# Feed-forward on the raw residual with centred weights, first norm's statistics in the fill, and other queue positions

### What does this kernel compute?

```python
h = tanh(concat(emb1[x // 128], emb2[x % 128]) @ W.T + b)          # 32 x 512 x 64
a = layernorm(h)                                                   # mean and variance over the 64 channels
wei = (a @ Wq)(a @ Wk).T / sqrt(32) + slope[head] * (s - t)        # 8 heads of 32, causal
h = h + softmax(wei) @ (a @ Wv) @ Wo + bo
h = h + layernorm(h) @ weight.T + bias
```

### What does the change do?

The second layer norm is no longer applied ahead of the feed-forward. The weights are centred over their input channels once, at set-up (`ffn_mean`), so that the raw residual may be multiplied; the product has two halves, residual times centred weights, and residual plus bias (identity and the bias row, with a row of ones in `ffn_in_t`). ScalarE copies the second half out of PSUM (`copy_sum`), and VectorE adds to it the first half times the reciprocal deviation (`scale_and_add`). The statistics of the first norm are taken for all rows in the fill, each row's behind a one-hot of the embedding; variance, deviation and shift follow in two parts, row 0 and rows 1 to 31. The max rows have one buffer for both groups in place of two. Nearly all places in the job lists differ. The order of GpSimd's jobs stays.

```diff
-PE_JOBS = [(-20, "x", 0), (-17, "qk", 0), (-17, "qk", 1), (-15, "qk", 2), (-10, "qk", 3), (11, "max", 0),
-           (13, "v", 0), (16, "v", 1), (21, "max", 1), (29, "mix", 0), (29, "mix", 1), (32, "mix", 2),
-           (33, "mix", 3), (38, "mix", 4), (39, "mix", 5), (42, "mix", 6), (44, "mix", 7), (47, "y", 0),
-           (54, "ft", 0), (57, "fo", 0)]
-ACT_JOBS = [(-26, "rsqrt1", 0), (-21.5, "apply1", 0), (-21.5, "apply1", 1), (-19.5, "x", 0), (-17, "qk", 0),
-            (-16, "qk", 1), (-13.5, "qk", 2), (-9, "qk", 3), (12.5, "max", 0), (14, "v", 0), (17, "v", 1),
-            (22, "max", 1), (35.5, "log", 0), (35.5, "norm", 0), (44, "log", 1), (44, "norm", 1),
-            (50, "rsqrt2", 0), (53, "apply2", 0), (53, "apply2", 1), (55, "ft", 0), (58.5, "fo", 0)]
-DVE_JOBS = [(-28, "bn1", 0), (-27, "moments1", 0), (-25, "shift1", 0), (-18.5, "x", 0), (-16.5, "qk", 0),
-            (-14.5, "qk", 1), (-12.5, "qk", 2), (-8.5, "qk", 3), (13, "max", 0), (22.5, "max", 1),
-            (22.5, "tails", 0), (26.5, "tails", 1), (31.5, "tails", 2), (37.5, "norm", 0), (38, "tails", 3),
-            (45.5, "norm", 1), (47.5, "y", 0), (47.5, "bn2", 0), (49.5, "moments2", 0), (51, "shift2", 0)]
-POOL_JOBS = [(21, "diagonals", 0), (22, "diagonals", 1), (23, "diagonals", 2), (37, "diagonals", 3),
-             (40, "h_bo", 0)]
+PE_JOBS = [(-19, "x", 0), (-16, "qk", 0), (-16, "qk", 1), (-14, "qk", 2), (-7, "qk", 3), (11, "max", 0),
+           (15, "v", 0), (17, "v", 1), (20, "max", 1), (30, "mix", 0), (30, "mix", 1), (30, "mix", 2),
+           (34, "mix", 3), (39, "mix", 4), (39, "mix", 5), (42, "mix", 6), (44, "mix", 7), (48, "y", 0),
+           (51, "ft", 0), (56, "fo", 0)]
+ACT_JOBS = [(-21, "apply1", 0), (-20, "apply1", 1), (-18.5, "x", 0), (-15, "qk", 0), (-15, "qk", 1),
+            (-12, "qk", 2), (-6.5, "qk", 3), (11, "max", 0), (15, "v", 0), (18, "v", 1), (21, "max", 1),
+            (34.5, "log", 0), (35.5, "norm", 0), (45, "log", 1), (45.5, "norm", 1), (52.5, "ft", 0),
+            (54, "rsqrt2", 0), (57.5, "fo", 0)]
+DVE_JOBS = [(-17.5, "x", 0), (-15, "qk", 0), (-15, "qk", 1), (-12.5, "qk", 2), (-5, "qk", 3), (12, "max", 0),
+            (22, "max", 1), (22.5, "tails", 0), (26.5, "tails", 1), (31.5, "tails", 2), (37.5, "norm", 0),
+            (38, "tails", 3), (47, "norm", 1), (48.5, "y", 0), (49.5, "bn2", 0), (51, "moments2", 0),
+            (58, "fo", 0)]
+POOL_JOBS = [(30, "diagonals", 0), (32, "diagonals", 1), (33, "diagonals", 2), (33, "diagonals", 3),
+             (47, "h_bo", 0)]
...
-                    act.activation(ffn_in_t[:], bank_of("ft")[:], ACT.Identity, bias=ffn_b_col[:, 0:1]).then_inc(ft_done, 1)
+                    act.copy(ffn_in_t[0:C, :], bank_of("ft")[0:C, :]).then_inc(ft_done, 1)
...
-                    act.copy(out_sb[:], bank_of("fo")[:, 0:T * C].rearrange("p (t c) -> p t c", t=T)).then_inc(out_ready, 1)
+                    act.copy(biased[:], bank_of("fo")[:].rearrange("p (t c) -> p t c", t=T)[:, :, C:2 * C]
+                             ).then_inc(sum_copied, 1)
...
+                    if row in FILL and r == RSQRT1_AT:
+                        rsqrt_first(FILL.index(row))
...
+            def one_hot_and_statistics(turn, i, r):
+
+                one_hot(turn, i, r)
+                b = TURN * turn + i
+                for n in range(1 if b == TURN else b - 2, b - 1):
+                    first_statistics(n)
...
+            def first_statistics(n):
+
+                for t in range(T):
+                    if t == 0:
+                        dve.wait_ge(h_done, n + 1)
+                    ins = dve.bn_stats(bn1[:, n * T + t, :], h_all[:, n, t, :])
+                ins.then_inc(bn1_done, 1)
...
+            def scale_and_add(row, d, _):
+                if row.has(d):
+                    n = row.b + d
+                    await_count(dve, out_stored, 16 * n)
+                    dve.wait_ge(rstd2_done, n + 1)
+                    dve.wait_ge(sum_copied, n + 1)
                     for t in range(T):
...
+                        ins = dve.scalar_tensor_tensor(out=out_sb[:, t, :], in0=bank_of("fo")[:, t * P:t * P + C],
+                                                       scalar=rstd2[:, t:t + 1], in1=biased[:, t, :],
+                                                       op0=ALU.mult, op1=ALU.add)
+                    ins.then_inc(out_ready, 1)
...
             def iteration(row):
                 for r in range(STEPS):
-                    embed_turns(row, r, one_hot)
+                    embed_turns(row, r, one_hot_and_statistics)
+                    if row in FILL and r == VARIANCE1_AT:
+                        for n in range(0, 1) if row is FILL[0] else range(BATCH - 2, BATCH):
+                            first_statistics(n)
+                        first_variance(FILL.index(row))
+                    if row in FILL and r == SHIFT1_AT:
+                        first_shift(FILL.index(row))
                     for d, name, c in jobs_at(DVE_JOBS, r):
                         work[name](row, d, c)
...
-                    pe.wait_ge(x2_ready, 2 * n + 2)
+                    pe.wait_ge(res_done, n + 1)
...
-                        ins = pe.matmul(bank_of("fo")[:, t * C:(t + 1) * C], ffn_in_t[:, t * P:(t + 1) * P],
+                        ins = pe.matmul(bank_of("fo")[:, t * P:(t + 1) * P], ffn_in_t[:, t * P:(t + 1) * P],
                                         ffn_rhs[:], start=True, stop=True)
...
+VARIANCE1_AT, RSQRT1_AT, SHIFT1_AT = 14, 14, 15
```

More of the change, by code:

```diff
@@ L100, in build @@
         x2 = sb("x2", [P, T, 2, C])
-        ffn_in = sb("ffn_in", [P, T, 2, C])
-        ffn_in_t = sb("ffn_in_t", [P, SEQ])
+        ffn_in = sb("ffn_in", [P, T, C])
+        ffn_in_t = sb("ffn_in_t", [C + 1, SEQ])
         h_bo = sb("h_bo", [P, T, C])
@@ L106, in build @@
         inv_sum = sb("inv_sum", [P, SEQ])
+        biased = sb("biased", [P, T, C])
         out_sb = sb("out_sb", [P, T, C])
@@ L110, in build @@
         wo_sb = sb("wo_sb", [P, GROUPS, C])
-        ffn_rhs = sb("ffn_rhs", [P, C])
+        ffn_rhs = sb("ffn_rhs", [C + 1, 2 * C])
         bo_bc = sb("bo_bc", [P, C])
-        ffn_b_col = sb("ffn_b_col", [P, 1])
+        ffn_mean = sb("ffn_mean", [C, 1])
         tok_b_bc = sb("tok_b_bc", [P, C])
@@ L121, in build @@
         unused = sb("unused", [P, 2, SEQ], BF16)
-        nm_high = [sb(f"nm_high{g}", [HG * T, P], F32R) for g in range(GROUPS)]
-        nm_low = [sb(f"nm_low{g}", [HG * T, P], F32R) for g in range(GROUPS)]
-        bn1 = sb("bn1", [P, T, 6])
+        nm_high = sb("nm_high", [HG * T, P], F32R)
+        nm_low = sb("nm_low", [HG * T, P], F32R)
         bn2 = sb("bn2", [P, T, 6])
-        mv1 = sb("mv1", [P, T, 2])
         mv2 = sb("mv2", [P, T, 2])
-        logv = sb("logv", [P, 2, T])
-        rstd1 = sb("rstd1", [P, T])
+        logv = sb("logv", [P, T])
+        rstd1 = sb("rstd1", [P, BATCH * T])
         rstd2 = sb("rstd2", [P, T])
-        shift1 = sb("shift1", [P, T])
-        shift2 = sb("shift2", [P, T])
+        shift1 = sb("shift1", [P, BATCH * T])
         tabs = sb("tabs", [P, 2, 3, C], BF16)
@@ L155, in build @@
                      .rearrange("p (e n) -> p e n", e=2)]
+        bn1 = probs[:, 1, 1, 2:4, :].rearrange("p k n -> p (k n)")[:, 0:BATCH * T * 6].rearrange("p (t s) -> p t s", s=6)
+        mean_sum, mean_gap, var1, logv1 = (probs[:, 1, 1, 4, i * BATCH * T:(i + 1) * BATCH * T] for i in range(4))
         onehot = [probs[:, 1, 1, i, :].bitcast(BF16).rearrange("p (e n) -> p e n", e=2) for i in range(2)]
@@ L218, in build @@
         fo_ready = sem("fo_ready")
+        sum_copied = sem("sum_copied")
         out_ready = sem("out_ready")
@@ L221, in build @@
         bn1_done = sem("bn1_done")
-        mv1_done = sem("mv1_done")
+        part1_done = sem("part1_done")
+        var1_done = sem("var1_done")
         log1_done = sem("log1_done")
@@ L260, in weight_bank, with norm_part @@
             return (-1, r + STEPS - LAG) if r < LAG else (0, r - LAG)
+        def norm_part(n):
+            return [first <= n < last for first, last in NORM_PARTS].index(True)
         def jobs_at(jobs, at):
@@ L352, in load_max_rows @@
                     sp.wait_ge(nm_row, 2 * n + g + 1)
-                    for part, rows in enumerate((nm_high[g], nm_low[g])):
+                    for part, rows in enumerate((nm_high, nm_low)):
                         sp.dma_start(stack[row.par(d)][ALIBI_ROWS + part:ALIBI_ROWS + part + 1, 0, g * HG:(g + 1) * HG,
@@ L521, in copy_max_rows @@
                     n = row.b + d
-                    await_count(act, nm_loaded[g], 16 * 2 * n)
+                    await_count(act, nm_loaded[1 - g], 16 * 2 * (n + g))
                     act.wait_ge(nmt_ready, 2 * n + g + 1)
-                    act.mul(nm_high[g][:], bank_of("max", g)[0:HG * T, 0:P], -1.0).then_inc(nm_high_done, 1)
+                    act.mul(nm_high[:], bank_of("max", g)[0:HG * T, 0:P], -1.0).then_inc(nm_high_done, 1)
             def log_sums(row, d, g):
```

(102 more changed lines are left out.)

8 lines of the change are left out of this document (3 added, 5 removed).

### What does the profiler show before the change?

The page is one execution under the profiler, slowest core; times in us unless marked ns, Lnnn a source line. Parts: engine busy times, 40 slices in busy tenths (PEclk is TensorE's granted clock), DMA queues, the critical chain, the costliest instruction groups (busy, mean ns, idle before and its releaser), DMA issues.

```text
span 945.0 us, 22944 instructions
## 1 busy us (share of the span) xinstructions
PE 870.4 (92%) x7495; PEld 614.6 (65%) x7495; DVE 721.5 (76%) x3008; ACT 695.0 (74%) x1540; POOL 694.4 (73%) x839
## 2 busy tenths in 40 slices
PE   3758999999999999999999999999999999999984
PEld 2656666666666666666666666666667666666653
DVE  4437888888888888888888788888888888887652
ACT  3333777777887887777788788777778878877563
POOL 7100988888888888888888888878888888888750
PEclk9875999999999999999999999999999999999897
DMA  5755555555556655556455655555655565555300
GB/s 164 259 108 129 123 119 119 133 130 135 119 119 140 138 127 119 119 133 141 111 131 120 138 133 129 120 117 137 141 117 119 123 142 133 119 125 120 72 8 12
DMA packets 86719, 116.72 MB, mean 124 GB/s; under 512 B 32773, under 2 KB 36421, under 8 KB 85829
## 3 DMA queue, kind: packets, MB, share of 16 engines
q1 hardware_dynamic: 86600, 115.26, 52.0%
HBM read 9.09 MB, written 4.26 MB: 14 GB/s over the span
## 4 chain that ended last, share of the span: by engine, by line
PE 80%; ACT 7%; DVE 4%; DMA 4%; SPq 3%; issue 2%; ACTq 0%; DVEq 0%
PE m_bank L850 18%; PE o_bank L885 18%; PE s_bank L868 17%; PE b_bank L950 6%; PE l_bank L898 6%; PE b_bank L969 3%; PE a_bank L930 3%; ACT inv_sum L539 2%; ACT log_sum L531 2%; SPq L364 2%; ACT probs L491 2%; DVE unused L680 2%; PE a_bank L919 2%; PE a_bank L920 2%; PE a_bank L908 2%
## 5 line engine op out<-in xcount | busy, mean ns | idle before, releaser
L680 DVE CUSTOM_DVE_ANT_0 unused<-m_bank,causal 128x512 bf16<-128x512 f32 (+3 forms) x1024 | 460.5, 485 | 135.9 <-PE m_bank L850 126.3
L491 ACT ACTIVATE probs<-s_bank 128x512 f32<-128x512 f32 x640 | 369.4, 596 | 79.3 <-PE s_bank L868 78.8
L419 POOL TENSOR_SCALAR_AFFINE_SELECT probs<-probs 128x640 f32<-128x640 f32 (+2 forms) x384 | 173.7, 485 | 196.6 <-ACT probs L491 196.3
L850 PE MATMUL m_bank<-stack 98*128 98x512 f32 (+3 forms) x1024 | 300.1, 356 | 10.7 <-DMA stack<-stack 8.6
L868 PE MATMUL s_bank<-stack 100*128 100x512 f32 (+3 forms) x1024 | 273.7, 329 | 25.4 <-ACT probs L491 22.1
L850 PEld LDWEIGHTS m_bank<-stack 98*128 98x128 f32 x1024 | 177.9, 194 | 141.5 <-issue 116.4
L303 POOL TENSOR_TENSOR tail<-probs 128x768 f32<-128x768 f32 x124 | 227.6, 1836 | 10.3
L868 PEld LDWEIGHTS s_bank<-stack 100*128 100x128 f32 x1024 | 184.8, 191 | 56.0 <-issue 26.5
L885 PE MATMUL o_bank<-probs,values 128*32 128x512 f32 (+3 forms) x2048 | 192.1, 448 | 2.0 <-DVE mixed L719 2.0
L306 POOL TENSOR_TENSOR tail<-tail,probs 128x512 f32<-128x512 f32 x124 | 158.9, 1282 | 9.7
L309 POOL TENSOR_TENSOR tail<-tail,probs 128x256 f32<-128x256 f32 x124 | 91.1, 735 | 9.7
(11 more groups left out here) (103 smaller groups left out, 1074.0 us busy)
## 6 DMA issues: line engine op xcount, KB each, us to landing
stack<-nat SPq DMA_DIRECT2D x768, 128.0 KB, 2.4
stack<-codes_scratch SPq DMA_DIRECT2D x3, 2048.0 KB, 9.1
out_dram<-out_sb SPq DMA_DIRECT2D x32, 128.0 KB, 2.3
probs<-codes_scratch SPq DMA_DIRECT2D x4, 256.0 KB, 6.2
probs<-codes_scratch SPq DMA_DIRECT2D x1, 1024.0 KB, 10.7
stack<-nm_high SPq DMA_DIRECT2D x64, 8.0 KB, 1.8
stack<-nm_low SPq DMA_DIRECT2D x64, 8.0 KB, 1.8
probs<-in_L_attn_Wq_dram SPq DMA_DIRECT2D x2, 64.0 KB, 4.9
```

Of the source, the lines that this page charges most:

```text
L419: ins = pool.affine_select(out=part, in_=part, compare_op=ALU.is_ge, fill=0.0, base=0, pattern=[[0, width], [1, P]], channel_multiplier=-1)
L491: act.activation(probs[:, g, half, k, :], s_bank[idx % 2][:], ACT.Exp).then_inc(exp_done, 1)
L680: ins = dve.tensor_tensor_reduce(out=unused[:, r % 2, col:col + extent * P], in0=src[:, col:col + extent * P], in1=causal[:, SEQ - extent ...
L850: ins = pe.matmul(dst[:, col:col + extent * P], st[0:ALIBI_ROWS, 0, head, diag:diag + P], st[0:ALIBI_ROWS, 1, head, 0:extent * P], start=T ...
```

### What were the times without the change?

| what | value |
|---|---|
| time, median of 3 runs | 945.94 us (945.81 to 948.59) |
| profiled execution: time / span | 946.73 us / 945.0 us |
| TensorE busy | 870.4 us (92%) |
| VectorE / ScalarE / GpSimd busy | 721.5 / 695.0 / 694.4 us |
| mean granted TensorE clock | 0.966 |
| TensorE busy from 120 to 860 us | 719.4 of 740 us |
| TensorE busy from 60 to 90 us | 19.2 of 30 us, granted clock 0.57 |
| first score matmul of row 0 starts | 68.91 us |
| last row: end of the residual sum / start of the last feed-forward product | 934.65 / 940.19 us |
| in between, on the chain of waits | statistics and moments 1.1, log 0.3, rstd 0.2, shift 0.2, application 1.1 (three of its four), transposes 1.1, copy 0.7 us |

### What was expected?

TensorE, busy 97% of the time in the steady rows, was taken to set the pace. From 945.9 us, rows -18, fill +16 and end -2.5 gave 941.4; predicted 941.5 us, range 925 to 958.

### What happened to the run time?

The edit saved 3.3% of the run time.

The changed kernel takes 914.40 us (median, 913.09 to 915.01), the kernel before 945.88 us (943.06 to 948.59): ratio 0.9666, 95% interval 0.9635 to 0.9696, or 31.5 us less. The profiled execution's span is 911.4 us against 945.0.

A forecast was written before the change was run, and what follows sets the result against it.

The forecast's parts named there:

- First step, the rows: Steady rows: less ScalarE work and waiting gives back 0.6 us a row, some 18 us over 30 rows.
- no longer stand side by side: Steady rows, ScalarE: log and inverse of the sums get separated, one reason for the 0.6 us a row.
- half of the waits for moments: Steady rows, ScalarE: half of these waits (32.7 us in 28 rows) would be removed.
- Second step, the fill: Fill: later query/key residual, stack loads and bias copy start first scores near 85 us instead of 68.9, 16 us lost.
- The early statistics: Fill: first-norm statistics between the one-hots, 0.60 us a row, so 28 rows should add about 6 us.
- Third step, the end: After the last residual: the norm's 3.6 us leave the path, scaling adds about 1 us; gain about 2.5 us.
- The strongest way to the other side: Steady rows give back only about 0.2 us, as TensorE's order sets their pace; about 953 us; slower had 0.33.

### Why was the prediction wrong: three terms, and the one that was sized from TensorE's busy time?

The prediction was 941.5 us, range 925 to 958, faster at 0.5. The kernel took 914.4. The direction was as forecast, and the fill and the end moved the way they were expected to. The largest term, what the steady rows give back, was less than half of what it measured, and two of the reasons given for it did not hold.

**The main cause of the gain.** The rows went from 26.02 to 24.73 us in the mean, 40.1 us over the 31 intervals between the first and the last residual, because TensorE no longer stands behind ScalarE: in 710 us of steady rows its waits for ScalarE's exponential fell from 17.4 us to 0.4, and all its idle time from 19.5 us to 1.1. Neither part of the change did that alone. It took the second norm's application off ScalarE and the new places in the queues (the numbers in the `*_JOBS` lists). In brackets is the typical row, the median interval:

| us a row | old places | new places |
|---|---|---|
| both norms worked in the rows | 26.02 (26.23) | 26.57 (26.60) |
| second norm's application removed | - | 24.84 (24.81) |
| that, and the first norm's statistics in the fill | 25.72 (25.97) | 24.73 (24.73) |

The new places alone made the kernel slower (969.1 us): the application's 1.4 us stood in an unbroken run of ScalarE work, and the chain of waits ran 1.9 us a row through what came behind it. In that run the second norm's transposes, copy and product stood one step apart, closer than in either kernel; how much of its loss is theirs is not settled. A second spread of the two norms' jobs was slower still (989.1 us), but had stalls of its own, so that no arrangement could hold the old work is not shown. The new work alone, at the old places and with ScalarE's copy of the second half ahead of the first norm's application, gained 0.3 us a row (937.7 us) and left TensorE's wait for the exponential at 18.0 us. At the new places the removal of the application, with the transposes and the product moved ahead as it allows, was worth 1.73 us a row, and the kernel with it but without the early statistics took 913.6 us, the same as the full change. Which of the new places gives the last 1.0 us of a row (25.72 to 24.73) is not settled. Moving log and inverse of the softmax sums alone in the kernel before left the typical row as it was (26.26 us); putting them back alone in the changed kernel cost 7 us a row. So they belong to an arrangement and are no gain of their own.

**First step, the rows: "0.6 us a row, some 18 us over 30 rows" (failed, a term mis-sized).** It measured 1.29 us a row in the mean of 31 and 1.50 in a typical row, 40.1 us in all. The failing argument was that "TensorE never waits long" and that "only about 21 us of visible TensorE idle" lay in the steady stretch, which I used to keep the term small. The visible idle time was no such bound. In 710 us TensorE was busy 690.5 us before and 708.9 after, 2.7% more, but it got through 27.0 rows before and 28.7 after, some 6% more, at a granted clock of 1.00 in both. Cut at the residuals, TensorE is busy for 25.55 us of a typical row before and for 24.73 after, with 210 matmuls in both. So of the 1.50 us gained 0.7 were visible idle time, and 0.8 were standing that was counted as busy. The chain of waits gave a closer number: in the row from 399.6 to 425.8 us it ran 2.0 us over log, inverse and exponential. The Trainium skill, in "Perfetto Trace Analysis", section "Identifying the Most-Contended Engine", calls the matmul busy share a poor measure of how close a kernel is to its limit, as pipelined matmuls look smaller in the trace, and goes by the share of peak FLOPs and the busy share of the weight loads instead. The trace agrees in that the weight loads followed the rows more closely: they were busy 483.6 of 710 us before and 519.5 after, 7.4% more.

**Two reasons given for that term.** That log and inverse "no longer stand side by side" is not shown as a cause: with that alone in the kernel before the time was 951.6 us, 0.7% slower. And "half of the waits for moments" did not go with the first norm's work: all 28 waits for moments between 120 and 860 us (32.7 us, `mv` L744) were for the moments of the second norm, which stay. These waits were still there with the new work at the old places (31.6 us) and gone with the old work at the new places. Their end did not speed up TensorE by itself, as that last kernel was slower.

**Second step, the fill: "16 us lost" (right in mechanism, too large).** The first scores started 10.1 us later, the row-0 residual 9.0 us. The last query/key residual did move behind all one-hots, variance, ScalarE and shift, but ended at 64.0 us and not at "about 69"; twelve stack loads took 7.7 us and not 9, since three of the 24 before had held the queue for 1.9 to 2.0 us and none of these did; the bias copy took 6.94 us as expected. The statistics did not stretch the last burst: one-hot and statistics of a row came every 0.90 us where TensorE was fast, but every 1.28 us where its clock was low, and that had been the pace before. The last one-hot began at 58.2 us, against 58.9 before. The first scores of the runs divide the delay: 68.9 us before, 76.6 with the new places alone, 70.7 to 71.3 with the new work alone, 79.0 with both. Taken alone, the places cost 7.7 us of it and the new work about 2.

**The early statistics.** They were expected to free ScalarE and VectorE in the rows. They did, by 0.11 us a row (24.84 to 24.73, 3.5 us in all), and brought the first scores 4.0 us later (74.97 to 78.97). The two cancel: 913.6 us without them, 914.4 with them.

**Third step, the end: "about 2.5 us" (right).** From the last residual to the end 10.8 us became 8.3: the product started 3.6 us sooner behind the residual, and from its start to the end took 1.1 us more.

**The strongest way to the other side**, rows that give back only 0.2 us, did not come. It is nearly what the new work at the old places does (0.3 us a row), and what the prediction lacked was that places and work gain together what neither gains alone.

### What carries over to other kernels?

Where queues run in order, taking work off an engine and moving its places are one change: each alone cost 2 to 3% here or gave 1%, and together they gave 3.3%. To size such a gain, count how many rows pass in a fixed stretch, and look in one steady row for pieces of the bottleneck's chain that belong to other engines, not at its idle time alone. Such a piece counts only where the bottleneck is also seen idle, and even there it said more than could be had: 2.0 us stood there and 1.5 were gained. Without the early statistics, at the new places, the chain of one row ran for 16.0 us over other engines and a load (412.1 to 428.0 us), and TensorE was busy for 15.85 of them. When a job is added, look at what stands ahead of it on its engine: moving a copy by one half step, ahead of the first norm's application, was worth 25 us.

### What did the runs show of the hardware that had not been expected?

Stalls that left TensorE idle for some 2.3 us a row cost 7 us a row. With log and inverse put back to their old places in the changed kernel, TensorE was busy 1.34 us of a stretch of 3.1 us, and the granted clock of the next 10.2 us was 0.50, the 1.2 GHz level. A stretch of 10.2 us at 0.50 came again in each row between 170 and 1055 us, the mean granted clock was 0.836 against 0.958 in the changed kernel, and a row took 31.70 us in place of 24.73. Most of the 7 us is therefore work at the low clock and not waiting. The output projection (16 records) took 1.87 us at the full clock and 3.31 at the half one. Stalls of 1.9 us a row, as with the new places alone, left the clock at 1.00. In "TensorE: Matmul & The Clock Gate", section "HAM oscillation — how this bites in real kernels", the Trainium skill tells of a wait repeated at each tile that makes every tile start at the low clock; the trace agrees, with 0.50 behind such a stretch in each of these rows. Here TensorE had not been idle for the whole of it: in the 3.1 us above its longest idle gap was 1.12 us.

Twelve SBUF-to-SBUF loads of 128 KB each held SyncE's queue for about 0.60 us apiece, with 0.04 us between them, 7.7 us for one group. In the fill the bias copy stands behind these issues, and the first scores behind the bias copy's own 6.94 us. That the issue time sets this pace and not the transfers is not shown: the DMA engines were 75% busy over the group and 89% from 66 to 72 us.
